# Setup of a layer on eight cores: modulation moved from TensorE to VectorE, the first product fed by chunks, a new order of loads, h2 of two halves kept on chip

**Profiler page.** One profiled execution on the slowest core, in us unless ns is written; L12 is line 12 of the kernel. 1 busy time (PEld: TensorE's weight loads), 2 busy tenths in 40 slices (PEclk: granted clock), 3 DMA queues, 4 the chain that ended last, 5 costly groups with the idle time before them and its releaser, 6 DMA issues.

```text
span 4039.9 us, 55698 instructions; the slowest of 8 cores (4012.5 to 4039.9 us)
## 1 busy us (share of the span) xinstructions
PE 3891.8 (96%) x19540; PEld 1793.4 (44%) x19540; DVE 1623.2 (40%) x3020; ACT 1289.3 (32%) x2044; POOL 314.9 (8%) x598
## 2 busy tenths in 40 slices
PE   4959999999999999999999999999999999999999
PEld 2425444444444444444444444444444444444444
DVE  1323225266156335255236335255236323343363
ACT  2334323244242233235242233335241220152413
POOL 1000000001000000001000000000000000000000
PEclk8979999999999999999999999999999999999999
DMA  9864744446375835335343836245433844344334
GB/s 174 165 146 105 198 85 124 84 133 164 63 164 131 208 88 121 90 103 131 68 117 105 206 84 125 75 100 140 79 99 92 190 90 81 66 133 86 90 80 129
DMA packets 125498, 475.90 MB, mean 118 GB/s; under 512 B 12073, under 2 KB 20653, under 8 KB 122542
## 3 DMA queue, kind: packets, MB, share of 16 engines
q0 software_dynamic: 85536, 351.84, 42.2%
q1 hardware_dynamic: 36864, 111.68, 7.7%
q10 hardware_dynamic: 2830, 8.81, 0.7%
HBM read 631.15 MB, written 78.12 MB: 176 GB/s over the span
## 4 chain that ended last, share of the span: by engine, by line
PE 93%; DMA 5%; issue 1%; DVE 1%; ACT 0%; POOL 0%; DVEq 0%; SPq 0%; POOLq 0%; ACTq 0%
PE p L347 36%; PE p L644 27%; PE p L700 16%; PE p L754 5%; PE p L479 5%; PE p L358 1%; DMA wring<-w 1%; PE p L434 1%; PE p L357 1%; DMA wring<-qT 1%; DMA wring<-wv 1%; DMA wring<-eqT 1%; DMA ml_split<-wring 0%; DMA wring<-wmod 0%; DMA wring<-cwo 0%
## 5 line engine op out<-in xcount | busy, mean ns | idle before, releaser
L644 PE MATMUL p<-u,wring 128*128 128x512 bf16 x5120 | 1117.2, 379 | 2.2 <-DVE hA L1406 2.1
L347 PE MATMUL p<-hbuf,wring 128*128 128x512 bf16 x4096 | 907.6, 380 | 15.0 <-DMA wring<-w 13.4
L644 PEld LDWEIGHTS p<-u,wring 128*128 128x128 bf16 x5120 | 499.7, 98 | 609.7 <-issue 8.1
L347 PEld LDWEIGHTS p<-hbuf,wring 128*128 128x128 bf16 x4096 | 398.5, 98 | 494.2 <-issue 24.7
L1520 DVE TENSOR_TENSOR u<-stmp,p 128x512 bf16<-128x512 bf16 x256 | 175.9, 687 | 769.2 <-PE p L347 684.7
L1006 ACT ACTIVATE stmp<-p 128x512 bf16<-128x512 f32 x256 | 152.8, 597 | 703.5 <-PE p L347 678.5
L700 PE MATMUL p<-hbuf,wring 128*128 128x512 bf16 x1344 | 347.8, 382 | 8.5 <-DVE wring L1377 8.5
L347 PE MATMUL p<-xz,wring 128*128 128x512 bf16 x1536 | 332.8, 379 | 0.0
L1314 DVE SCALAR_TENSOR_TENSOR acc<-gtmp,dcols,acc 128x512 f32<-128x512 f32 x384 | 283.0, 742 | 0.0
L960 ACT ACTIVATE hA<-p 128x512 f32<-128x512 f32 x224 | 132.5, 597 | 417.7 <-PE p L700 412.9
L1332 DVE TENSOR_TENSOR gtmp<-p,grow 128x512 f32<-128x512 f32 x192 | 132.7, 691 | 323.2 <-PE p L644 323.1
(11 more groups left out here) (190 smaller groups left out, 3222.8 us busy)
## 6 DMA issues: line engine op xcount, KB each, us to landing
wring<-w POOLq DMA_DIRECT2D x192, 512.0 KB, 7.1
wring<-ml_split POOLq DMA_DIRECT2D x48, 896.0 KB, 5.0
wring<-ml POOLq DMA_DIRECT2D x80, 512.0 KB, 7.8
wring<-f POOLq DMA_DIRECT2D x64, 512.0 KB, 6.2
wring<-m_split POOLq DMA_DIRECT2D x36, 896.0 KB, 5.6
wring<-m_sc POOLq DMA_DIRECT2D x44, 512.0 KB, 5.3
wring<-c POOLq DMA_DIRECT2D x40, 512.0 KB, 7.3
xz<-x_fm SPq DMA_DIRECT2D x32, 512.0 KB, 5.8
```

The costliest lines, as they stand in the source:

```text
L347: m = t.matmul(p[:, cols], lhs(k), rhs(k), start=k == 0, stop=k == n - 1)
L644: m = t.matmul(p[:], w[:, k, :], u[:, k, half(n)], start=k == 0, stop=k == 15)
```

**Old kernel.**

- median of 3 runs: 4043.66 us (4041.77 to 4048.44)
- profiled execution: 4041.6 us, span of its slowest core 4039.9 us
- spans of the cores: 4012.5 to 4039.9 us
- PE busy (core 0): 3891.8 us, 96% of the span
- PE busy from 0 to 420 us, by 40ths of the span (101 us each): 4, 9, 5, 9 tenths
- granted clock of PE in these: 8, 9, 7, 9 tenths of full speed
- busy share of the DMA engines in these: 9, 8, 6, 4 tenths
- DVE / ACT busy in the span: 1623.2 / 1289.3 us (40% / 32%)
- chain that ended last: PE 93%, DMA 5%

**Task.**

```python
mod = (silu(c) @ wmod).reshape(8, 6, 1, 1024)      # wmod is 1024 x 6144
sa, ca, ga, sb, cb, gb = (mod[:, i] for i in range(6))
ga, gb = (sign(g) * maximum(abs(g), 0.25) for g in (ga, gb))
h = layernorm(x) * (1 + ca) + sa                   # x is 8 x 4096 x 1024
q, k, v = split(h @ W_qkv + b_qkv)
s = (q @ k.T) / 512 * band(256)                    # no softmax
x = x + ga * (layernorm(s @ v) * ln_w + ln_b)
h = layernorm(x) * (1 + cb) + sb                   # "h2" in the kernel
rw, sel = top_2_of_4(h @ router_w + biases); rw = softmax(rw)
e0 = (silu(h @ w1) * (h @ w3)) @ w2                # 4096 hidden
e1 = gelu((((h @ eq) @ me_wv) @ me_wo) @ c1) @ c2  # 2048 hidden
syn = h @ syn_w; a = layernorm(syn + (syn @ ce_wv) @ ce_wo)
e2 = layernorm(a + relu(a @ f1) @ f2) @ gen
e3 = gelu(h @ ml1) @ ml2                           # 4096 hidden
return x + gb * sum_over_selected(rw * e)          # biases left out here
```

**Change tried.**

- Modulation: wmod is laid out by output rows, each row of 1024 against silu(c), which is copied to all partitions. VectorE multiplies and sums a row tile of 128x1024 per instruction (48 of them). wmod no longer passes through the ring: it lands in five tiles of its own (parts of `grow`, `stmp` and a new buffer `modx`).
- The first product of the setup (block 0 of m0) runs with its contraction chunk outermost over all eight PSUM banks, and the matrix kT comes in eight pieces with a semaphore each; the first half of x is loaded behind the fourth piece.
- The list of loads has a new order; wmod comes behind the operands of the first products. The order of work changes with it: the attention steps 0 to 8 are woven into f1t, four go into m2, eight stand alone, and the rest are woven into e1t, e2t and m1. The last seven steps of half 1 are done in expert 0 of the first pair.
- h2 of halves 0 and 1 is written by ScalarE straight into `hbuf`, without a store and a load. Expert 0 of the first pair begins with six chunks on the first half alone, then six on the second; its router work stands ten positions later.
- The scratch for the descriptors of dynamic DMA is set to 8192 bytes.

```diff
-WHOLE = ("kT", "cwv", "synL", "mwv", "mwo")
+WHOLE = ("cwv", "synL", "mwv", "mwo")
+KT_PIECES = 8
+MOD_TILES = 5
+FIRST = 6
+
+STEP_AT = {"m0": (), "f1t": tuple(range(9)), "m2": (12, 13, 14, 15), "e1t": tuple(range(16)),
+           "e2t": (0, 1, 2, 3, 4, 5, 6, 7, 8, 9, 10, 11, 12, 13, 14, 15), "m1": tuple(range(32))}
+
+
+def hidden_order(q, part):
+
+    order = [(c, n) for c in range(16) for n in range(2)]
+    if q == 0 and part == 0:
+        order = [(c, n) for n in range(2) for c in range(FIRST)] + order[2 * FIRST:]
+    return order
+
+
+def router_steps(q, i):
+
+    if q:
+        return (i,)
+    return (i - 11, 21) if i == 31 else (i - 11,)
...
-    nc = bass.Bass("TRN2", target_bir_lowering=False)
+    nc = bass.Bass("TRN2", target_bir_lowering=False, dynamic_dma_scratch_size=8192)
...
+        modx = sbt("modx", [128, 2, 2048], BF16)
...
+        def mod_tile(s):
+
+            if s % MOD_TILES >= 3:
+                return modx[:, s % MOD_TILES - 3, :]
+            if s % MOD_TILES == 2:
+                return stmp[:, :, :].rearrange("p k t -> p (k t)")
+            return grow[:, 2 * (s % MOD_TILES):2 * (s % MOD_TILES) + 2, :].rearrange(
+                "p e t -> p (e t)")
+
+        def mod_sem(s):
+            return S[f"modld{s % MOD_TILES}"]
...
-            def modulation(first, last):
-                for mc in range(first, last):
-                    if mc % 2 == 0:
-                        w = weights((0, "wmod", mc // 2), 256)
-                    key = ("mod", mc)
-                    off = (mc % 2) * 128
-                    group(take("F", key, "dve"), lambda k: w[:, k, off:off + 128],
-                          lambda k: silc[:, k:k + 1], key, cols=slice(0, 1))
-                    if mc % 2 == 1:
-                        release((0, "wmod", mc // 2))
-
-            def product(nm, lhs, rhs_of, blocks, work, steps, extra=None):
-
-
-                count = 0
+            def first_block():
+
+                for m in range(8):
+                    claim(m, ("m0", 0, m))
+                    frees[m] = "act", ("m0", 0, m)
+                rhs = []
+                for k in range(8):
+                    if k % 4 == 0:
+                        rhs.append(weights((0, "qT", k // 4), 512))
+                    t.wait_ge(S[f"kTld{k}"], 16)
+                    for m in range(8):
+                        mt = t.matmul(P[m][:], kT[:, k, m * 128:(m + 1) * 128],
+                                      rhs[k // 4][:, k % 4, :], start=k == 0, stop=k == 7)
+                        if k == 7:
+                            mt.then_inc(S["mm"], C.sig("mm", ("m0", 0, m)))
+                column(("ck", 0), lambda m: [rhs[k // 4][:, k % 4, m * 128:(m + 1) * 128]
+                                             for k in range(8)], "bk", 4)
+                release((0, "qT", 0))
+                release((0, "qT", 1))
...
-            a = attention(0)
-            whole_weight("kT")
-            product("m0", kT, "qT", range(2), a, 8)
-            t.wait_ge(S["act"], C.at("act", "silc"))
-            modulation(0, 8)
+            a = itertools.chain(attention(0), attention(1))
+            ask((0, "qT", 0))
+            for k in range(4):
+                ahead("kT", k)
+            ask((0, "qT", 1))
+            for k in range(4, 8):
+                ahead("kT", k)
+            ask((0, "qT", 2), (0, "qT", 3))
             ahead("cwv")
-            modulation(8, 16)
             ahead("synL")
-            run(a, 5)
+            ask(*((0, "cwo", j) for j in range(4)))
+            for i in range(5):
+                ahead("wmod", i)
+            ask((0, "wv", 0), (0, "wv", 1))
+            for i in range(5, 8):
+                ahead("wmod", i)
+            ask((0, "wv", 2), (0, "wv", 3))
+            ask(*((0, "m0", j) for j in range(4)))
+            ahead("mwv")
+            ask((0, "eqT", 0), (0, "eqT", 1))
+            ahead("wmod", 8)
+            ask((0, "eqT", 2))
+            ahead("wmod", 9)
+            ask((0, "eqT", 3))
+            ahead("wmod", 10)
+            ahead("wmod", 11)
+            ahead("mwo")
+            for i in range(12, 20):
+                ahead("wmod", i)
+            bias_rows()
+            key_constant()
+            first_block()
+            product("m0", kT, "qT", range(1, 2), a)
             column("wkb", of_whole(kT), "bq", 8)
-            key_constant()
-            bias_rows()
-            run(a, 4)
-            ahead("mwv")
             whole_weight("cwv")
             whole_weight("synL")
-            product("f1t", cwv, synL, range(1), a, 8)
-            modulation(16, 24)
-            product("f1t", cwv, synL, range(1, 2), a, 8)
+            product("f1t", cwv, synL, range(2), a)
             column("t1c", of_whole(cwv), "bs", 8)
             t.wait_ge(S["act"], C.at("act", ("f1t", 1, 7)))
-            product("m2", f1t, "cwo", range(1), a, 8, synL)
-            modulation(24, 40)
-            product("m2", f1t, "cwo", range(1, 2), a, 7, synL)
-            ahead("mwo")
+            product("m2", f1t, "cwo", range(2), a, synL)
+            run(a, 8)
             whole_weight("mwv")
-            a = attention(1)
-            product("e1t", mwv, "eqT", range(2), a, 13)
+            product("e1t", mwv, "eqT", range(2), a)
             column("t1m", of_whole(mwv), "be", 8)
-            run(a, 4)
             whole_weight("mwo")
             t.wait_ge(S["act"], C.at("act", ("e1t", 1, 7)))
-            product("e2t", mwo, e1t, range(2), a, 16)
+            product("e2t", mwo, e1t, range(2), a)
             column("t2m", of_whole(mwo), "t1m", 8)
             t.wait_ge(S["act"], C.at("act", ("e2t", 1, 7)))
-            product("m1", e2t, "c1", range(4), a, 15)
-            modulation(40, 48)
+            product("m1", e2t, "c1", range(1), a)
+            run(a, 4)
+            ask(*((0, "c1", j) for j in range(2, 8)))
+            for i in range(20, 24):
+                ahead("wmod", i)
+            product("m1", e2t, "c1", range(1, 4), a)
...
+                    ready = {}
+                    for i, (c, n) in enumerate(hidden_order(q, part)):
+                        slot = part * 8 + c // 2
+                        if slot not in ready:
+                            ready[slot] = (weights((q, "w1", slot), 256),
+                                           weights((q, "w3", slot), 256))
+                        w1, w3 = ready[slot]
                         off = (c % 2) * 128
-                        for n in range(2):
-                            if part == 0 and c == 0:
-                                t.wait_ge(S[f"h2load{n}"], 16 * (q + 1))
-                            for nm, w, sem in (("u1", w1, "act"), ("u3", w3, "dve")):
-                                key = (q, nm, part, c, n)
-                                group(take("F", key, sem), lambda k: w[:, k, off:off + 128],
-                                      lambda k: hbuf[:, k, half(n)], key)
-                            if c % 2 == 1 and n == 1:
-                                release((q, "w1", i))
-                                release((q, "w3", i))
-                            if part == 0:
-                                router(2 * c + n)
-                            next(work, None)
+                        if part == 0 and c == 0:
+                            if q:
+                                t.wait_ge(S[f"h2load{n}"], 16 * q)
+                            else:
+                                t.wait_ge(S["act"], C.at("act", (n, "h2", 7)))
+                        for nm, w, sem in (("u1", w1, "act"), ("u3", w3, "dve")):
+                            key = (q, nm, part, c, n)
+                            group(take("F", key, sem), lambda k: w[:, k, off:off + 128],
+                                  lambda k: hbuf[:, k, half(n)], key)
+                            if q == 0 and part == 0 and i < 4 and nm == "u1":
+                                next(work, None)
+                        if c % 2 == 1 and n == 1:
+                            release((q, "w1", slot))
+                            release((q, "w3", slot))
+                        if part == 0:
+                            for k in router_steps(q, i):
+                                router(k)
+                        next(work, None)
...
+                        if st == 43 and hh == 0:
+                            s.wait_ge(S["mm"], C.at("mm", "t1m"))
                         for fc in (2 * st - 86, 2 * st - 85):
                             s.wait_ge(S["dve"], C.at("dve", (hh, "ln2", "mul", fc)))
-                            s.activation(hA[:, fc, :], xb[:, fc % 4, :], AF.Identity,
+                            out = hA[:, fc, :] if hh > 1 else hbuf[:, fc, half(hh)]
+                            s.activation(out, xb[:, fc % 4, :], AF.Identity,
                                          bias=modc[:, 24 + fc:25 + fc],
                                          scale=dcols[:, DC_CBPL + fc:DC_CBPL + fc + 1]).then_inc(
...
```

(168 more changed lines are left out.)

85 lines of the change are left out of this document (38 added, 47 removed).

**Forecast.** The prediction took the setup, where the change acts, to be bound by transfers. It summed 63 (waits) + 10 (products) + 8 (clock) - 6 (expert 0) = 75 us, from 4044 to 3969 us, between 3942 and 4002.

**After the run.** New time over old: 0.9937, so faster.

The changed kernel takes 4018.92 us (median of 5 runs, lowest 4015.55) against 4048.44 us for the kernel before (median of 5, lowest 4041.77), a ratio of 0.9937 with a 95% interval of 0.9922 to 0.9951. That is some 25 us less, outside the forecast range; 75 us had been forecast. Medians take in a few disturbed runs, the ratio doesn't. The profiled execution has core spans of 3992.6 to 4013.8 us.

The account below looks back on a forecast made before the run.

Parts of the forecast that it names:

- the last term: Expert 0 of the first pair: seven attention steps moved in and waits of the first halves, a cost of some 6 us.
- the waits that go: Setup: of 123 us in which the chain stands still for transfers, 63 us were to go.
- the products and the clock: Setup: modulation products leave TensorE, 9.8 us (counted as 10), and less time at the lower clock, perhaps 8 us.
- the order of the loads: Setup: wmod, 24 slots of 512 KB or 74 us of transfers, moves behind the operands that TensorE needs first.
- five pieces of the chain of waits: Setup before the change: standstills of 33.9, 15.4, 30.3, 15.3 and 28.3 us, each for a transfer, 123 us in all.
- The 60 us that stay: Setup: waits expected to remain: start 12, pace of kT 10, cwv and synL 20, m0 and wv or eqT 18.
- The start: Setup: the first product starts after its first pieces, at an estimated 12 us instead of 37, then paced by kT.
- VectorE (nothing counted): Setup: the 48 modulation sums cost about 59 us on a mostly idle VectorE, so no cost was counted.
- The strongest other side: VectorE stands before late wmod tiles and smaller descriptor scratch slows all transfers: 4060 us; chance of slower 0.04.

**Why the forecast of 75 us came to 25.**

**The measured outcome.** The setup (all work ahead of expert 0) became 55.8 us shorter (mean of the eight cores), and expert 0 and the split products of the first pair (h2 by the matrices m2 and m1) became 29.3 us longer. The forecast was 81 us for the first and 6 us for the second. Each half of the sum missed by about 25 us, and the kernel took 4018.92 us, above the stated range of 3942 to 4002. The step that failed most is the last term, 6 us for what moves into expert 0. In the setup the waits that go were counted too high, so were the products and the clock, and new waits for VectorE and ScalarE were put at nothing.

**Main cause of the gain: the order of the loads (right, shown for 21 of the 56 us).** The prediction said that the setup is bound by transfers and gains as wmod moves behind the operands that TensorE needs first. With five of the 24 tiles of wmod put ahead of two operand matrices and nothing else changed, the setup ended 21 us later and the ratio to the kernel before was 1.000: without this order nothing of the net gain is left. From 80 to 100 us the transfers were as full as before, but TensorE worked 19.89 of 20 us instead of 4.43. The other 35 us of the setup's gain weren't separated by a run. The waits of TensorE for wmod itself (18.7 us before, as a mean) must be among them, as it no longer reads wmod; how much of that is the move to VectorE and how much the order is open.

**The waits that go (63 us counted, 47 measured): sizes wrong, and what stays is right by luck.** The prediction took 123 us of waits from five pieces of the chain of waits and let 60 us stay. TensorE's idle time in the setup was 109 us before and 61 us after, as means over the cores.

- The figure for before was too high, since a piece of the chain named DMA can run while TensorE still works on something else. In the five pieces TensorE of core 0 was idle for 99.6 us. Most of the difference lies in the piece "89.70 30.29 DMA wring<-wv", during which TensorE worked for 19.2 us. The idle time of the engine that bounds the kernel was the figure to add up.
- The 60 us that stay agree with 61 us only as a sum. They had been counted as the start and as waits for transfers. Measured were 16.8 us of start, 15.3 us of waits for transfers, and 29 us in which TensorE waited for VectorE or ScalarE. Start and transfers together went from 93 to 32 us, near the 63 us forecast; the waits for the two other engines grew from 16 to 29 us, and the prediction had put that at nothing.

**The start (12 us forecast, 22 measured, and 10 us of it worth nothing).** That the start comes early was one of the gains counted. In the changed kernel VectorE made its first constants from 15.9 us on, when the last of their inputs had landed, and the bias rows and the key constant, now ahead of the first product, were done behind them. But with the whole of kT awaited before the first product, which so began 9.8 us later, the setup ended no later (375.7 against 378.0 us): the later start took away nearly all of the wait for synL of 10.8 us at 57 us. The time at which synL lands pins this stretch, and not the start.

**Products and clock (10 and 8 us counted, 8 in all measured).** TensorE was busy 325 us of the setup before and 317 us after. The 384 products of one column were 11.7 us of its time before (the 9.8 us of the prediction are 320 of them). The granted clock was at its lower level, 1.2 GHz, for 88 us of the setup before and 42 us after, but for most of that time TensorE was idle and lost nothing by it: it worked 25.0 us at that level before and 22.8 us after, which is worth about 1 us (an estimate, if work at half the clock takes twice as long). That the busy time fell by 8 us and not by 13 was not traced further.

**VectorE (nothing counted).** The sums cost 1.22 us each, as estimated, 58.7 us in all. But VectorE works in order, and a gate of the attention needs the sums of tiles that come late. In the chain of waits of the changed kernel this is

```profile
173.00 40.72 DMA stmp<-wmod
213.89 1.23 DVE gtmp L1294 x2
```

and TensorE stood 9.8 us at 208 us behind it, in the LayerNorm sums of half 0. Ahead of all LayerNorm sums of the setup it waited 18.8 us on average, where it had waited 0.7 us before. That another place for these tiles would remove this wasn't tried.

**What is given back (6 us counted, 29 measured): the step that failed.** The prediction saw "seven steps moved into expert 0" as a little work. It didn't ask what hangs on the place of the later steps. Three causes were separated by runs (the stages: part 1 and part 2 of expert 0 each work half of its hidden rows and end with an out stage; a position is one chunk of hidden rows, and one step of attention, or two, is woven in behind it):

- The first pair had four extra places for seven extra steps, so the attention of halves 2 and 3 ran three steps late. The store of h2 of half 3 came at 845.5 us, after the split products had begun at 838.0, and these need its buffer: TensorE waited 10.0 us. With three more steps in part 2 of expert 0 that stage fell from 88.6 to 77.6 us and the out stage before it by 1.2 us.
- By the same lag the value weights were wanted right behind the release of their slots in the ring, which cost 7.2 and 7.3 us (core 4), while the kernel before never waited for them and waited twice for weights of the hidden rows, 1 to 5 us each. All waits for weights in these stages were 5.4 us before and 13.7 us after, as means. With the lag made up by position 7, they were 6.1 us, part 2 of expert 0 fell from 162.3 to 158.2 us (158.0 before) and the kernel took 0.9894 of the time before.
- The attention of half 2 asked for its x while that buffer was still being written by half 1. ScalarE and VectorE stood in order at that wait, and TensorE behind them. With four empty steps between (made up for later) part 1 fell from 175.8 to 168.3 us (165.0 before).

Making up the lag by position 7 took 18.2 us off these stages, and with the four empty steps as well they were 24.9 us shorter than in the changed kernel, of the 29.3 us given back. Of the rest 3.3 us lie in part 1. There TensorE was idle 6.4 us instead of 2.8 before, 2.5 us of it ahead of results of VectorE (tiles u and w); why these come later is open.

Not all of the 29.3 us is idle time: that grew by 24 us in these stages, and the other 5 us are work that took longer, a part of it at the lower clock that followed a long wait. Behind the wait of 10.0 us the changed kernel shows this window (core 4; the granted clock of 0.50 is the lower level, 1.2 GHz):

```profile
850.00:854.00 4.00, 3.55 (x8) 1.31 (x10) 0.09 (x1) 1.17 (x3) 0.00 (x0) 0.50 0.79 326
```

How the wait for x looks at the start of expert 0, in the timeline of the changed kernel:

```profile
383.94 1.28 ACT L1088 ACT_TABLE_LOAD   x1
...
385.23 0.60 ACT L1088 ACTIVATE stmp<-p 128x512 bf16<-128x512 f32 x1
385.85 1.28 ACT L862 ACT_TABLE_LOAD   x1
...
388.60 1.28 ACT L1088 ACT_TABLE_LOAD   x1
...
390.05 6.55 SPq L1754 DMA_DIRECT2D xz<-x_fm  x4
...
403.02 1.15 ACT L875 ACTIVATE sq<-xz 128x512 bf16<-128x512 f32 x2 [4.43 <-DMA xz<-x_fm]
...
404.15 0.38 PE L399 MATMUL p<-xb,sums 128*128 128x512 bf16 x1 [4.68 <-DVE xb L1167]
```

x is asked for at 390.05 us, as soon as half 1 lets its buffer go, and is there 13 us later; the first step of half 2 stands before it. ScalarE also loads its tables three times here, 1.28 us each, as Silu and the woven Ln and Exp take turns; what that costs TensorE no run here separates. The Trainium skill ("ScalarE: Activation LUTs", section "What ACT_TABLE_LOAD costs") gives about 1283 ns for the load, which this trace shows, and a drain of about 1380 ns on top. The trace differs there: the activation starts 0.01 us behind the load (385.23 behind 383.94 + 1.28), and the next load 0.02 us behind the activation, and the measurement decides.

**Was beginning with one half worth it?** With expert 0 on both halves in turn, and the seven steps at the end of the setup, the kernel took 0.9902 of the time before, less than the changed kernel's 0.9937 (the intervals just touch: 0.9880 to 0.9923 and 0.9922 to 0.9951). TensorE then waited 10.5 us once for h2. So this part of the change cost more than it saved, and only with the lag made up early, at 0.9894, is it level with that. With x of half 2 wanted two positions later as well the ratio was 0.9863, the lowest measured, but its interval (0.9837 to 0.9888) still overlaps 0.9880 to 0.9923.

**The strongest other side** had two parts. That VectorE, working in order, stands before late wmod tiles and holds up layer norms came about in part: those are the 9.8 us at 208 us. That the smaller descriptor scratch slows the transfers of all stages shows nowhere: behind the split products all stages together took 3078.1 us against 3076.6, and the runs with a lower ratio had the same scratch.

**What to carry to other kernels.**

Where transfers bind a stage, put the loads in the order in which the bounding engine needs them, and find the one landing that pins it: here an earlier start ahead of that landing was worth nothing. Count the gain from the idle time of the bounding engine, since pieces of a chain named for a transfer can overlap its work, and sort what is left by the engine or transfer that ended it. Where work is woven in steps between other work, adding steps without as many places moves all later steps: go through each thing that is timed by a step (a store that frees a buffer, a weight's place in a ring, a load into a buffer just released) before calling the move free.

**What the runs showed of the hardware that was not expected.**

- Five tiles of 512 KB put ahead of synL delayed TensorE by 20 us, which is 131 GB/s for 2.6 MB, less than the 165 to 234 GB/s that the windows of the changed kernel show between 60 and 100 us. Other transfers ran beside them: x of half 0 came sooner in that run (a median of 22.8 us from issue to landing instead of 34.0, core 0). Whether that is all of it is open.
- A store of h2 (1 MB) took from its issue at 845.46 us to about 849.4 us to land, and TensorE waited 10.0 us for work that hung on it.
- Stages far from the change differ by some us between runs (3075.1 to 3081.1 us for all behind the split products, as means over the cores of one run), so effects below 5 us are better read from a stage than from the total.
